# Local attention: ScalarE copies the next turned rows between its two copies of turned exponentials

## The edit

ScalarE's list of a step held the two copies of turned exponentials of tile n one after the other, and then the copy of the turned rows of tile n+4. After the change the copy of the rows stands between the two. Nothing else is changed: no operation is added, removed or resized, and no semaphore or buffer is another. Where tile n+4 lies beyond the layer (the last four tiles), or tile n before it, the list is the same as it was.

```diff
             def step(layer, n):
-                run(layer, n, (take_k, 1), (take_q, 1), (square, 3), (take_et, 0, 0), (take_et, 0, 1), (take_h, 4),
+                run(layer, n, (take_k, 1), (take_q, 1), (square, 3), (take_et, 0, 0), (take_h, 4), (take_et, 0, 1),
                     (exp, 1, 0), (exp, 1, 1), (take_o, 0))
```

## What the kernel has to compute

```python
# DIM 128, DEPTH 2, HEADS 8, DIM_HEAD 64, WINDOW 64; x as (2, 1024, 128) in the reference, here 4 x 1024 rows
def _layer(x, ...):
    h = shift_token(x)                     # second half of the columns comes from the row before
    q, k, v = jnp.split(h @ wqkv, 3, axis=-1)
    q = l2norm(to_heads(q)) * qs
    k = l2norm(to_heads(k)) * ksc
    q, k = rotary_xpos(q, k)
    o = local_attention(q, k, v)           # each window of 64 queries sees its own and the previous 64 keys
    x = x + o @ wo
    ...                                    # layer norm and a GELU feed-forward
def local_attention(q, k, v):
    ...
    sim = jnp.einsum('bhwid,bhwjd->bhwij', bq, bk)
    sim = jnp.where(mask, -jnp.finfo(sim.dtype).max, sim)
    attn = jax.nn.softmax(sim, axis=-1)
    out = jnp.einsum('bhwij,bhwjd->bhwid', attn, bv)
```

## Baseline

| what | before |
|---|---|
| time, median of 3 (lowest to highest) | 1697.83 us (1696.91 to 1702.92) |
| the profiled execution: time, span | 1702.91 us, 1700.8 us |
| TensorE matmul busy | 1576.0 us, 93% |
| VectorE busy | 1396.2 us, 82% |
| ScalarE busy | 1182.2 us, 70% |
| GpSimd busy | 803.6 us, 47% |
| mean granted TensorE clock | 0.966 of full speed |

### One profiled run, no edit

How to read it: one execution, slowest core, us unless ns; L and a number is a source line. 1 busy time by engine, 2 the same in 40 slices (tenths; PEclk the granted TensorE clock), 3 DMA queues, 4 the chain that set the end, 5 groups by cost and what they waited for, 6 DMA issues and landing times. The chain is left out here.

```text
span 1700.8 us, 40986 instructions
## 1 busy us (share of the span) xinstructions
PE 1576.0 (93%) x14986; PEld 804.1 (47%) x14986; DVE 1396.2 (82%) x2940; ACT 1182.2 (70%) x2452; POOL 803.6 (47%) x621
## 2 busy tenths in 40 slices
PE   6799999999999999979999998999999989799887
PEld 4222233232222322245677765667776755444454
DVE  7899999999999999668999996689999969343355
ACT  5288888888888888856888774278877844555421
POOL 6412222222222214339888891388888825655201
PEclk8599999999999999989999999999999999999899
DMA  5214110000000000112223222222242222000001
GB/s 179 65 27 136 36 41 21 21 20 21 20 21 21 23 22 16 51 57 48 57 56 85 60 55 70 71 56 56 60 96 60 52 61 64 1 1 1 1 20 31
DMA packets 125210, 79.10 MB, mean 47 GB/s; under 512 B 51438, under 2 KB 111904, under 8 KB 124758
## 3 DMA queue, kind: packets, MB, share of 16 engines
q1 hardware_dynamic: 122742, 75.24, 17.2%
q10 hardware_dynamic: 1184, 0.71, 0.2%
q0 software_dynamic: 1088, 0.55, 0.1%
HBM read 42.65 MB, written 16.79 MB: 35 GB/s over the span
## 5 line engine op out<-in xcount | busy, mean ns | idle before, releaser
L1320 DVE TENSOR_REDUCE hd_top<-kept_pair 128x1 f32<-128x512 f32 x992 | 605.5, 684 | 26.9 <-PE kept_pair L1139 26.7
L1283 ACT ACTIVATE hd_E<-kept_pair 128x1024 f32<-128x1024 f32 x512 | 524.3, 1024 | 88.6 <-PE kept_pair L1158 66.7
L1175 PE MATMUL kept_pair<-hd_E,l_V 128*32 128x256 f32 x4096 | 328.1, 392 | 18.0 <-ACT hd_O L1258 17.8
L1139 PE MATMUL kept_pair<-l_K,l_Q 48*128 48x512 bf16 x992 | 326.8, 390 | 2.6
L1158 PE MATMUL kept_pair<-l_Q,l_K 50*128 50x512 bf16 x1024 | 310.8, 384 | 2.2 <-ACT hd_E L1283 1.5
L1086 POOL TENSOR_TENSOR hd_inv<-hd_OS,hd_minus 128x16 f32<-128x16 f32 x30 | 87.2, 2907 | 424.3 <-ACT hd_OS L1271 411.7
L2056 POOL TENSOR_TENSOR w_inv<-w_ss,w_mhalf 128x16 f32<-128x16 f32 x64 | 186.2, 2910 | 0.2 <-DVE w_ss L2129 0.2
L1950 ACT ACTIVATE kept_pair<-kept_pair,w_nb 128x128 f32<-128x128 f32 x512 | 178.1, 364 | 6.5 <-DVE w_nb L2142 4.8
L2045 POOL TENSOR_TENSOR w_C<-w_C,w_N 128x1024 f32<-128x1024 f32 x64 | 151.0, 2360 | 57.5 <-DVE w_N L2116 57.2
L1175 PEld LDWEIGHTS kept_pair<-hd_E,l_V 128*32 128x32 f32 x4096 | 81.9, 108 | 172.0 <-issue 125.0
L1158 PEld LDWEIGHTS kept_pair<-l_Q,l_K 50*128 50x128 bf16 x1024 | 58.9, 94 | 196.4 <-issue 186.1
(11 more groups left out here) (276 smaller groups left out, 2873.8 us busy)
## 6 DMA issues: line engine op xcount, KB each, us to landing
w_VA<-w_V SPq DMA_DIRECT2D x127, 128.0 KB, 2.3
l_Q<-q_parts SPq DMA_DIRECT2D x181, 32.0 KB
l_K<-k_parts SPq DMA_DIRECT2D x168, 32.0 KB
m<-early_rows SPq DMA_DIRECT2D x64, 64.0 KB, 1.7
f_H<-m SPq DMA_DIRECT2D x32, 128.0 KB, 2.8
f_X<-m SPq DMA_DIRECT2D x16, 256.0 KB, 3.1
q_parts<-pj_ptq SPq DMA_DIRECT2D x8, 384.0 KB, 3.4
k_parts<-pj_ptk SPq DMA_DIRECT2D x8, 384.0 KB, 3.1
```

The lines of the kernel that those rows point to most:

```text
L1139: nc.tensor.matmul(px[:, :], Q[m.j][rows, m.z, b, t * P:(t + 1) * P], K[m.j][rows, b, k * 512:(k + 1) * 512], start=True, stop=True).then_ ...
L1175: last = nc.tensor.matmul(pO[VW * b:VW * b + VW, cols], V[n.j][:, b * NT + g, :], E[g % SLOTS][:, b, cols], start=(g == 0 and half == 0), ...
L1283: nc.scalar.activation(E[g % SLOTS][:, 2 * k:2 * k + 2, :], pS[k][:, :, :], ACT.Exp).then_inc(exped[k], 1)
L1320: nc.vector.tensor_reduce(top2[m.z][:, ROW_ORDER[q], k:k + 1], pX[slot][:, :], AX.X, ALU.max).then_inc(topped, 1)
```

## Measured

Run time went down by 0.75%.

| | before | with the change |
|---|---|---|
| time, median (lowest to highest) | 1699.01 us (1696.91 to 1702.92) | 1687.88 us (1683.24 to 1689.29) |
| ratio, 95% interval | | 0.9925 (0.9911 to 0.9939) |
| span of the profiled execution | 1700.8 us | 1681.3 us |

A forecast was written before the change was run, and what follows sets the result against it. TensorE was taken to set the pace, standing only ahead of the weighing for ScalarE's copy of the rows. 56 x 0.13 = 7.3 us gained, about 1 us given back: 1691.3 us expected, range 1687.5 to 1697.0.

The forecast's parts named there:

- The likeliest case: Whole kernel: time within 0.5% of before, chance 0.73; faster by over 0.5% had 0.24, slower by over 0.5% 0.03.
- the place: ScalarE's list: the 0.27 us copy of the rows moves into idle time, about 962.0 to 962.3; the second copy keeps its place.
- the exponentials gain the kernel nothing: ScalarE's exponentials: no gain, as they wait for the maxima, which end near 963.0.
- the size of one step's gain: Ahead of the weighing: 0.13 us counted per step, 0.17 us at most; 7.3 us, at most 9.5 us, over 56 steps.
- the 0.17 us: Release of the weighing at 963.01, when the second copy ends, and not 963.18: 0.17 us earlier at most.
- The charge: Weighing's weight load: about 0.04 us for each wait that follows, three before the change and four after.
- what is given back: Some 16 steps with the feed-forward's norm on VectorE: may give back most of their part, about 1 us in all.
- The strongest way to the other side: Copy of the rows held up: each second copy 0.16 us later, 9 us, about 1707 us; slower by over 0.5% 0.03.

## Looking back

### Why the prediction was right in its mechanism and short in its size

The prediction: the weighing stands for ScalarE's copy of the turned rows, the change moves that copy into time in which ScalarE stands, each of 56 steps gains 0.13 us and at most 0.17, and the kernel ends at 1691.3 us, likeliest within 0.5% of before. Measured: 1687.88 us against 1699.01, a ratio of 0.9925 (0.9911 to 0.9939). The likeliest case did not come: the kernel is faster by more than 0.5%. The time lies just inside the range given, 1687.5 to 1697.0, but only because the kernel before is 1.2 us slower in this comparison than the 1697.83 us that the range was worked out from; against that time the range ends at a ratio of 0.9939, and the measured one lies beyond it.

**The main cause.** TensorE no longer stands ahead of the weighing for a small copy that ScalarE had queued behind a large one. From the start of the v matmul, which makes the values and stands just ahead of the weighing in TensorE's list, to the weighing it took 1.16 us before and 0.95 us after, a step 8.13 and 7.92 us, and TensorE's idle time in 27 steps fell from 3.69 to 0.02 us. This is shown, not argued: with a copy of the same size put back behind the second copy of exponentials and awaited by the weighing, the distance was 1.19 us and the ratio to the kernel before 1.0005 (0.9991 to 1.0019); with the same copy there but not awaited, 0.95 us and 0.9926 (0.9907 to 0.9945). Only what the weighing waits for counts; 0.30 us more for ScalarE to do in that place doesn't.

Why the weighing has to wait for a copy that it reads nothing from: both use one PSUM bank, and the output of the weighing is written over the columns that hold the rows (`pO[:, 1, :]`), so it would destroy rows not yet copied. The Trainium skill ("PSUM — Partial Sum Buffer", "PSUM bank collisions raise a hardware error") says that two engines in one bank and one group of 32 partitions at the same time raise an error, even where their bytes differ. No run here shows that, as every kernel that ran keeps the two in order.

**Right: the place.** The prediction put the copy at about 0.04 us after the turn of the rows, ahead of the second turn of exponentials, and the second copy where it was. It began 0.04 us after the turn (866.75 to 866.79), and the second copy still begins 0.20 us after the v matmul.

**Right: the exponentials gain the kernel nothing.** After the change they begin 0.03 us behind VectorE's maxima. A 0.30 us copy ahead of them that nothing waits for made that 0.12 us, and left the kernel at the time of the change.

**Wrong: the size of one step's gain.** The prediction took the 0.17 us between the ends of the two copies as the most that could be gained, took off a charge of 0.04 us for a semaphore wait, and counted 0.13 us. Measured, the first matmul of the weighing came 1.16 - 0.95 = 0.21 us earlier after the start of the v matmul. Three things were off.

- The charge isn't there. It came from sharing out the lag of 0.18 us, from the end of the copy of the rows to the weight load, over the three waits that stand behind. But with four waits behind, the load began only 0.07 us after the second copy of exponentials, in the last two tiles of a layer, with the rows copied ahead of both copies, and with the second copy held back by another one. With the two waits for the exponentials put behind the other four, the lag in those last tiles was 0.11 to 0.12 us, so longer and not shorter. The Trainium skill ("Perfetto Trace Analysis", "Identifying Dependency Chains") says that an instruction that waits on several engines may have instructions with the additional wait conditions ahead of it. A charge by their number did not show in this place.
- The 0.17 us supposed the same lag behind both copies, and that is wrong: 0.18 us behind the copy of the rows, 0.07 us behind the second copy of exponentials. The weight load did move by 0.17 us, from 1.13 to 0.96 us after the start of the v matmul, but by luck. By its lag the second copy would have let the load go at 0.20 + 0.59 + 0.07 = 0.86 us, and something else held it until 0.95 to 0.96.
- A term was missing. The first matmul began 0.03 us after the start of a load that had waited for ScalarE, and together with it after the change. With the 0.17 us of the load that makes the 0.21 us, up to rounding.

The gain ends at 0.95 us because the second copy stops being what is awaited: holding it back by 0.08 us moved the weighing by 0.02 us, and by 0.20 us, by 0.13 us. The other things that the weighing waits for were long done: in the steps after the change the residual sum ended 1.85 us ahead of the start of the v matmul, and the last transfer of values had been issued 2.8 us or more ahead of it in all steps but one at an edge, where the median from issue to landing is 2.3 us. What holds the weighing then is TensorE's own sequence, by exclusion; which part of it was not measured.

**The size could have been read from the trace before.** The last tiles of a layer have no copy of rows between the exponentials and the weighing, since no tile follows that could be turned. In the kernel before, one of them reads:

```profile
1010.89 1.02 PE L1749 MATMUL kept_pair<-early_wqkv,early_rows 128*128 128x512 f32 x2
1011.09 0.58 ACT L1957 COPY w_ET<-kept_pair 128x512 f32<-128x512 f32 x1 [1.22 <-PE kept_pair L1785]
1011.84 0.20 PEld L1800 LDWEIGHTS kept_pair<-w_ET,w_VA 128*64 128x64 f32 x4 [0.76 <-issue]
```

From 1010.89 to 1011.84 is 0.95 us, what the change gave the other 56 tiles. 56 x 0.21 = 11.8 us, and 1697.83 - 11.8 = 1686.0 us, if every step gained.

**Right in sum, not in number: what is given back.** Some 16 steps in which VectorE also works for the feed-forward's norm were to give back about 1 us. Six did, and gave back all of theirs. The first step of each layer took 8.18 and 8.14 us before and 8.21 and 8.15 us after; no run shows why. Two more in each layer, when the statistics of 0.86 us come into the step, still took 8.12 us. In one of these, after the change, the projection's weight load waited 0.75 us for ScalarE's output copy:

```profile
936.40 0.86 DVE L1471 BATCH_NORM_STATS2 f_stats<-f_H 128x6 f32<-128x128 f32 x4
...
943.11 0.30 PEld L1807 LDWEIGHTS kept_pair<-early_lwo,w_OT 128*128 128x128 f32 x2 [0.75 <-ACT w_OT L1943]
```

Six steps at 0.2 us are 1.2 us; two of them are not of the kind that was counted, so the sum came out partly by luck. The other 50 steps at 0.204 us, by the mean of 19 undisturbed ones, are 10.2 us, beside the 10.1 us that the two layers lost between the traces. The medians differ by 11.1 us; where the rest comes from is open. Behind the two layers the trace after the change was 5.6 us shorter, at a granted clock of 0.96 and not 0.94, and whether the change has a part in that no run shows.

**The strongest way to the other side** was that the copy of the rows, held up, would delay the second copy. In the order of the change it doesn't. With the rows ahead of both copies it does: ScalarE stood 1.65 us for them, the distance was 1.11 us, and the ratio 0.9976 (0.9962 to 0.9991), so even then the kernel wasn't slower than before.

### What to carry to other kernels

In an engine's fixed list, put a small copy where its input is just ready and the engine stands anyway: behind a longer operation it holds up whoever waits for both, and too early it makes the longer one wait (0.9976 here, against 0.9925 in between). Before pricing such a move by subtracting the ends of operations, look for steps of the same trace in which the operation is missing, as at the edges of a pipeline: they show the distance that is left, with every lag in it. The label "issue" on a weight load doesn't say that it waited for nothing: here it stood on a load whose wait was put in by hand.

### What the runs showed of the hardware that was not expected

The lag from the recorded end of a ScalarE copy to a TensorE weight load that waits for it was not one number; it ran from 0.05 to 0.18 us, and to 0.26 in single steps. The size of the copy doesn't set it alone. At the weighing the load began 0.17 to 0.18 us after most copies of 128 x 128 elements, the rows before the change and a copy put in by hand that the weighing waited for. At the start of the first layer, in the kernel before, the v matmul waits for the same copy of 128 x 128, and its load began 0.05 us after the copy's end at 767.35:

```profile
767.09 0.26 ACT L1923 COPY early_rows<-kept_pair 128x128 f32<-128x128 f32 x1
...
767.40 0.50 PEld L1749 LDWEIGHTS kept_pair<-early_wqkv,early_rows 128*128 128x128 f32 x2 [2.10 <-ACT early_rows L1923]
```

Behind copies of 128 x 512 it was 0.05 us at the projection (958.57 to 958.62 before the change), 0.07 to 0.08 us at the weighing, and 0.11 to 0.12 us when the waits for them were put last. So neither the size nor the number of waits that follow explains all of it, and what does was not tried.
